# Six small stages of a fused decoder kernel, written out step by step instead of in loops

## The edit

The six stages are written out without `Fori`, every step's instructions in line with constant semaphore values, and in another order:

- mlp: PE's order is up(i), transposes of step i+1, down(i-1). The hidden products go to banks 0 to 3, the output alternates between banks 6 and 7, `z_t` and `y_t` alternate as transposed input. DVE works two steps ahead with `z` and handles the tail of step i-2. In L0_mlp1 the gain and the offset move from DVE to POOL, and the next tail's adds wait for them (`tail_done`).
- single: PE transposes rows of `x` directly (the copy to `z` goes), two steps ahead, after `rows_done` of these four rows. k's bias moves from DVE to ACT. The probabilities are not multiplied by the inverse sum; the inverse is applied when the output is added, one `scalar_tensor_tensor` a row. The context has two buffers of its own with two semaphores; probabilities and v have two buffers. ACT's order in a step is: transposed probabilities of i-1, k and q of i+1, `z_t` of i+2, exponential of i.
- cosine: PE transposes `x` directly; the two products that make q_cos and q_sin move from DVE to POOL, where they stand behind the eight indirect DMAs and the two root computations of a step.

```diff
@@ pe_experts
+            front(0)
+            for i in range(MLP_STEPS + 1):
+                if i < MLP_STEPS:
+                    up(i)
+                if i + 1 < MLP_STEPS:
+                    front(i + 1)
+                if i:
+                    down(i - 1)
@@ dve_experts
+            def tail_add(i):
+                eng.wait_ge(sem["y_ps"], after["y_ps"](0, i + 1))
+                if p["store"] == "a":
+                    eng.wait_ge(sem["tail_done"], after["tail_done"](0, i))
+                dve_tail_add(eng, l, i, psum[6 + i % 2][:, :].rearrange("p (t c) -> p t c", t=4))
...
+            for i in range(MLP_STEPS + 2):
+                if i == MLP_STEPS + 1:
+                    dve_early_front(eng, l + 1)
+                if i + 2 < MLP_STEPS:
+                    dve_front_stats(eng, l, i + 2)
+                if i >= 2:
+                    tail_add(i - 2)
+                    dve_tail_stats(eng, l, i - 2)
+                if i + 2 < MLP_STEPS:
+                    dve_front_norm(eng, l, i + 2)
+                if i >= 2:
+                    dve_tail_norm(eng, l, i - 2)
@@ pool_experts
+            for i in range(MLP_STEPS + 2):
+                if i == MLP_STEPS + 1:
+                    pool_early_front(eng, l + 1)
+                if i + 2 < MLP_STEPS:
+                    pool_front_rstd(eng, l, i + 2)
+                if i >= 2:
+                    pool_tail_rstd(eng, l, i - 2)
+                    if p["store"] == "a":
+                        tail_affine(i - 2)
@@ pe_single
+            for i in range(SINGLE_STEPS + 1):
+                if i < SINGLE_STEPS:
+                    scores(i)
+                if i:
+                    transposed_probs(i - 1)
+                if i + 1 < SINGLE_STEPS:
+                    project_qk(i + 1)
+                if i + 2 < SINGLE_STEPS:
+                    transposed_x(i + 2)
+                if i:
+                    values(i - 1)
+                if i + 1 < SINGLE_STEPS:
+                    project_v(i + 1)
@@ dve_single
+            for i in range(SINGLE_STEPS + 2):
+                if i < SINGLE_STEPS:
+                    shift(i)
...
+                if i >= 2:
+                    tail_add(i - 2)
+                    dve_tail_stats(eng, l, i - 2)
+                if i + 1 < SINGLE_STEPS:
+                    v_out(i + 1)
+                if i < SINGLE_STEPS:
+                    sums(i)
+                if i >= 2:
+                    dve_tail_norm(eng, l, i - 2)
@@ pool_cosine
+            q_weights(0)
+            for i in range(COSINE_STEPS + 1):
+                if late_before(l) and i < GROUPS:
+                    pool_gather(eng, l - 1, GROUPS + i, range(0, 2))
+                if i:
+                    pool_tail_rstd(eng, l, i - 1)
...
+                if late_before(l) and i < GROUPS:
+                    pool_gather(eng, l - 1, GROUPS + i, range(2, 4))
+                if late_before(l) and 1 <= i < 1 + GROUPS:
+                    pool_late_rstd(eng, l - 1, GROUPS + i - 1)
+                if i + 1 < COSINE_STEPS:
+                    q_weights(i + 1)
```

More of the change, by code:

```diff
@@ L2183, in _ @@
                            .then_inc(ring, 16)
+                elif p["kind"] == "single":
+                    b = SingleBuffers()
+                    for j in range(steps):
+                        if j == 2:
+                            spare_block(l)
+                        if j >= 2:
+                            eng.wait_ge(sem["v_ps"], after["v_ps"](0, j - 1))
+                        eng.dma_start(b.ctx[0:CTX, j % 2, :], ctx_t[:, j * BANK:(j + 1) * BANK])\
+                           .then_inc(sem[f"ctx_in{j % 2}"], 16)
                 elif p["ctx"]:
@@ L2451, in expert_chunks @@
[L2451 to L2459, removed]
+                self.h = arena[:, 0:2 * 4 * BANK].rearrange("p (b c n) -> p b c n", b=2, c=4)
+                self.zt = (z_t, y_t)
+        MLP_STEPS = batch // 4
@@ L2476, in up @@
[L2476 to L2520, removed]
-                    front(i + 1)
-                down(i, ne - 1)
@@ L2524, in pe_experts @@
[L2524 to L2552, removed]
-                        ins = eng.activation(b.exps[:, :, 0:8], b.shifted[:, :, 0:8], ACT.Exp)
-                        if p["shared"]:
-                            ins = eng.activation(b.exps[:, :, 8:9], b.logits[:, :, 8:9], ACT.Exp,
-                                                 scale=-1.0)
-                        ins.then_inc(sem["route_exp"], 1)
-                if more:
-                    front(i + 1)
-            run_steps(eng, batch // 4, front, body)
@@ L2931, in body @@
                 ins.then_inc(sem["o_ps"], 1)
-                if more:
-                    front(i + 1)
-            run_steps(eng, batch // 4, first, body)
+            transposed_x(0)
+            project(0)
+            transposed_x(1)
+            for i in range(COSINE_STEPS):
+                states(i)
+                if i + 1 < COSINE_STEPS:
+                    project(i + 1)
+                if i + 2 < COSINE_STEPS:
+                    transposed_x(i + 2)
+                output(i)
         def act_cosine(eng, l):
```

596 lines of the change are left out of this document (254 added, 342 removed).

## The computation

```python
x = _layernorm(x + _L0_attn_ref(...));  x = _layernorm(x + _L0_xattn_ref(x, ctx_512, ...));  x = _layernorm(x + _L0_ffn_ref(...))
x = _layernorm(x + _L1_attn_ref(...));  x = _layernorm(x + _L1_xattn_ref(x, ctx_512, ...));  x = _layernorm(x + _L1_ffn_ref(...))
x = _layernorm(x + _L2_attn_ref(...));  x = _layernorm(x + _L2_xattn_ref(x, ctx_512, ...));  x = _layernorm(x + _L2_ffn_ref(...))
x = _layernorm(x + _L3_attn_ref(...));  x = _layernorm(x + _L3_xattn_ref(x, ctx_512, ...));  x = _layernorm(x + _L3_ffn_ref(...))
# mlp (inside L0_xattn twice, inside L1_attn once): h = gelu(ln(y) @ W1 + b1);  y + h @ W2 + b2
# L2_xattn, L3_xattn: q = x Wq + bq, k = ctx Wk + bk, v = ctx Wv + bv;  softmax(q k^T) v     (one head)
# L3_attn: qn = relu(q), kn = relu(k), each times cos and sin of the position;
#          out = q_cos (k_cos^T v) + q_sin (k_sin^T v), head by head
```

## Where the time went without the edit

| | |
|---|---|
| median of 3 runs | 4016.25 us (4009.55 to 4018.53) |
| profiled execution | 4017.27 us, span 4015.5 us |
| busy: PE, PEld, DVE, ACT, POOL | 76%, 58%, 55%, 37%, 31% of the span |
| granted TensorE clock over the span | 0.873 of full speed |

### Profiler output for the unedited kernel

How to read it: one execution, slowest core, us unless ns; L and a number is a source line. 1 busy time by engine, 2 the same in 40 slices (tenths; PEclk the granted TensorE clock), 3 DMA queues, 4 the chain that set the end, 5 groups by cost and what they waited for, 6 DMA issues and landing times. The chain is left out here.

```text
span 4015.5 us, 88331 instructions
## 1 busy us (share of the span) xinstructions
PE 3064.1 (76%) x33512; PEld 2325.3 (58%) x33512; DVE 2227.3 (55%) x6269; ACT 1478.7 (37%) x2818; POOL 1263.6 (31%) x1353
## 2 busy tenths in 40 slices
PE   6887998699875877887799955888998558665472
PEld 4665776577653765665566644656775446543361
DVE  3555776588753343644577762347765533655333
ACT  2332443344331432343365522336664124212130
POOL 3553222100015122422133443226432332412424
PEclk9997999899987978999799967989997668877686
DMA  6000000000001220000100001210001012100122
GB/s 228 3 3 9 2 2 13 8 6 6 6 27 46 72 57 18 13 3 23 51 11 9 9 31 56 61 42 20 2 1 37 24 54 74 45 30 20 56 80 62
DMA packets 135417, 132.48 MB, mean 33 GB/s; under 512 B 25728, under 2 KB 113792, under 8 KB 134016
## 3 DMA queue, kind: packets, MB, share of 16 engines
q1 hardware_dynamic: 118656, 93.60, 7.3%
q0 software_dynamic: 16384, 33.59, 2.8%
HBM read 69.45 MB, written 57.67 MB: 32 GB/s over the span
## 5 line engine op out<-in xcount | busy, mean ns | idle before, releaser
L1625 DVE TENSOR_REDUCE arena<-banks 128x16 f32<-128x2048 f32 x128 | 289.5, 2262 | 304.9 <-PE banks L1406 293.0
L736 PE MATMUL banks<-weights,arena 128*128 x1120 | 350.7, 434 | 0.2
L2125 POOL TENSOR_TENSOR arena<-arena 128x1024 f32<-128x1024 f32 x128 | 249.5, 1956 | 292.4 <-DVE arena L2083 292.3
L1602 ACT ACTIVATE arena<-banks 128x1024 f32<-128x1024 f32 x256 | 248.1, 1021 | 194.5 <-PE banks L1424 191.5
L1635 DVE RECIPROCAL arena<-banks 128x256 f32<-128x256 f32 x128 | 223.5, 1749 | 131.1 <-PE banks L1465 70.6
L950 POOL DMA_INDIRECT a_state<-yd,a_state x192 | 187.8, 978 | 325.2 <-DMA yd<-a_state 271.1
L846 ACT ACTIVATE arena<-banks 128x256 f32<-128x256 f32 (+2 forms) x320 | 124.3, 388 | 439.0 <-PE banks L736 290.5
L757 PE MATMUL banks<-weights,arena 128*128 (+2 forms) x1440 | 233.9, 293 | 55.8 <-issue 22.2
L2372 POOL TENSOR_TENSOR t_var_eps<-t_meanvar,eps 128x2 f32<-128x2 f32 (+1 forms) x132 | 26.3, 199 | 792.3 <-DVE t_meanvar L2363 792.3
L1176 DVE TENSOR_TENSOR arena<-arena,banks 128x176 f32<-128x176 f32 (+2 forms) x240 | 102.4, 427 | 270.8 <-ACT arena L846 219.9
L2249 POOL TENSOR_TENSOR var_eps<-meanvar,eps 128x4 f32<-128x4 f32 (+1 forms) x80 | 16.1, 201 | 720.4 <-DVE meanvar L2227 700.3
(11 more groups left out here) (297 smaller groups left out, 7308.1 us busy)
## 6 DMA issues: line engine op xcount, KB each, us to landing
arena<-xd SPq DMA_DIRECT2D x320, 64.0 KB
xd<-zeros SPq DMA_DIRECT2D x4, 4352.0 KB, 28.2
yd<-a_state SPq DMA_DIRECT2D x120, 128.0 KB
yd<-arena SPq DMA_DIRECT2D x40, 128.0 KB
weights<-in_w_L_ffn SPq DMA_DIRECT2D x1, 4372.5 KB, 13.0
weights<-in_w_L_ffn SPq DMA_DIRECT2D x1, 3076.0 KB, 10.5
xd<-x_state,arena POOLq DMA_INDIRECT x192
a_state<-yd,a_state POOLq DMA_INDIRECT x192
```

Of the source, the lines that this page charges most:

```text
L736: ins = eng.matmul(dst, b.xt[:, k % 2, :], w[:, bass.ds(at + n * inner, inner)], start=True, stop=True)
L1602: eng.activation(b.p[:, n % 2, gs, :, :], b.s[:, gs, :, :], ACT.Exp, scale=p["scale"])\
L1625: eng.tensor_reduce(b.max[:, n % 2, :].rearrange("p (g s) -> p g s", g=4)[:, :, 0:4], b.s[:, :, :, :], AX_X, ALU.max).then_inc(sem["s_max" ...
L2125: eng.tensor_tensor(probs, probs, bcast(b.rec[:, n % 2, hs], 2, P), ALU.mult)\
```

## Forecast, written ahead of the run

Untouched looped stages were taken as bound by a chain round the engines once a step, at a lowered clock. Gains of 64.5 (mlps), 63.7 (crosses) and 21 (L3_attn) make 149: 4017 to 3868, 3867 as median; 8-in-10 range 3832 to 3932.

## On the chip

The edit saved 3.7% of the run time.

The changed kernel takes 3863.31 us (median of 4 runs, 3858.8 to 3866.2) against 4017.39 for the kernel before on the same chip: a ratio of 0.9629, 95% interval 0.9605 to 0.9653. The prediction was 3867. The profiled execution has a span of 3857.1 us against 4015.5, so the two traces differ by 158.4 us.

A forecast was written before the change was run, and what follows sets the result against it.

The forecast's parts named there:

- the wait: mlps: PE waits 2.85 us a step for `z`; a whole step of lead removes it, leaving PE steps of 7.6.
- the tail's ring through POOL: L0_mlp1: adds, statistics, root, product and POOL's gain and offset make 8.5 us a step, ending that stage; 16.0 gained.
- these two stages go at PE's pace: L0_mlp2 and L1_mlp: PE's 7.6 us a step bounds, DVE catching up before L0_mlp2's last output; 27.5 and 21.0 gained.
- the starts: mlps: first output 12.8 us after the first up; slow start costs 1.7 in L0_mlp2, low clock about 2.6 in L1_mlp.
- a slow step that did not come: Crosses: small gaps on PE cost one low-clock step, 5.4 us (12.2 - 6.8), taken off in each stage.
- the first rival: Crosses: the low clock stays, steps are PE's 12.2 us, L2_cross gains 11 and L3_cross 7; 3930 us total; chance 0.17.
- POOL is the bound over the first steps: L3_attn: gathers, roots and q's products make POOL's step 14.9 us for four steps, bringing it to 3525.
- the rest is DVE's, about 7 us a step: L3_attn after POOL's four gathering steps: DVE sets the pace and the last add ends at 3550; 21 gained in the stage.
- A wait that the sum left out: L0_mlp1 and L3_attn: POOL products could wait for DVE instructions, some 0.7 us a step, 9 in all; not in the sum.
- The sign of a clock of 0.97 in the mlps and 0.85 in the crosses: Expected in the changed profile: PEclk 0.97 or more in the mlps and over 0.85 in the crosses.
- The rival of closed rings: A single `z`, `res` or `z_t` keeps steps in line, only starts and hidden table loads change: about 4005 us; chance 0.05.
- that of the low clock everywhere: All six stages get 1.2 GHz, mlps cost 15.1 us a step: 4114 us, slower than before; chance 0.04.

The follow-up runs named there:

- experiment 1: Changed kernel with the mlps still written out but in the loops' old order, up(i), transposes(i+1), down(i): 3913.24 us, 0.9737 of the kernel before.
- experiment 5: Changed kernel with two tail buffers in L0_mlp1 and the next stage's first root issued ahead of POOL's step 6 products: 3855.50 us, 0.9594.
- experiment 2: Changed kernel with both crosses without their lag, probabilities transposed and multiplied with v inside step i: 3944.38 us, 0.9821 of the kernel before.
- experiment 3: The kernel with crosses without their lag, plus eight unused transposes of x a step in PE's gaps: 3899.51 us, 0.9721 of the kernel before.
- experiment 4: Changed kernel with, in the crosses, k projected twice on PE (0.9630) or, separately, v's output written twice on DVE (0.9625).
- experiment 6: Changed kernel with q's two products taken off POOL in L3_attn, DVE scaling the output halves as it adds them: 3852.82 us, 0.9598.

## Review

### Why the prediction came out right

**mlps: the wait right, the bound right in two of three (71.2 gained, forecast 64.5).** The lead takes the wait away (experiment 1), PE follows itself at 7.45 (forecast 7.6), and in L0_mlp1 the tail's ring through POOL decides at 8.45 (forecast 8.5, experiment 5). POOL's wide product takes 1.09 there, 0.98 was assumed. The last adds stand behind POOL's pair as forecast: 10.7 us after the adds before them (735.66 to 746.35), 2.2 more than a step. In L0_mlp2 "these two stages go at PE's pace" failed: DVE's first adds follow each other at 8.0 and then 6.8 us, the sizes of the forecast, but DVE does not catch up. PE's last products end at 1146.57, and the last row group's first add comes at 1149.79 (shown above):

```profile
1139.26 7.31 PE L2483 MATMUL banks<-weights,arena 128*128 128x128 f32 x64
```

It still gains more than forecast, and so does L1_mlp, 3.8 us each: the seven steps take 51.0 and 50.3 us instead of 53.2, and the starts were put 1.6 and 0.9 too long.

**Crosses: the bound right, its size too long, and a slow step that did not come (80.7 gained, forecast 63.7).** The clock was granted, so the first rival fell; experiments 2 and 3 show that it was granted early because PE has no gaps. DVE sets the step as forecast (experiment 4), at 6.35 us and not 6.8. It is busy 18.33 of 18.97 us in three such steps: 6.1 a step where the sum had 5.8, and 0.2 instead of 0.9 for the hand-overs. PE's step is 6.05 where the sum had 6.5, for without gaps its blocks follow each other closer than taken (scores 3018.11, transposes 3019.11, k 3019.64, q 3020.69, x 3021.65, values 3022.09, v 3023.07, scores 3024.16). So PE runs ahead of DVE, and the step at the low clock, taken off for small gaps on PE, did not come. Five steps of 0.45 and that slow one are 7.7 us a stage; 9.3 and 7.7 came. The start makes the difference: the first row product comes 25.6 us after the last add before in L2_cross and 27.2 in L3_cross. What the low clock costs a step is in experiment 2: 13.95 where the first rival had 12.2; that experiment has the chain too, which the rival left out.

**L3_attn: the mechanism right while it gathers, the steps behind it mis-sized (11.4 gained, forecast 21).** POOL is the bound over the first steps: its last gather ends 63.0 us after the stage's first product (3410.08), forecast 67.1 from the same point (3525 less 3457.9). The products cost 1.25 to 1.31, between the bounds and above 0.98. What failed is "the rest is DVE's, about 7 us a step". These are the first add of row group 3 and those of the next three:

```profile
3409.57 0.68 DVE L2355 TENSOR_TENSOR res<-banks,x_state 128x512 f32<-128x512 f32 x1
...
3423.76 0.68 DVE L2355 TENSOR_TENSOR res<-banks,x_state 128x512 f32<-128x512 f32 x1
...
3436.11 0.68 DVE L2355 TENSOR_TENSOR res<-banks,x_state 128x512 f32<-128x512 f32 x1
...
3443.84 0.68 DVE L2355 TENSOR_TENSOR res<-banks,x_state 128x512 f32<-128x512 f32 x1
```

With the last add at 3448.41, shown above, the first two steps take 14.2 and 12.35 us, and only the last two are short (7.7 and 4.6). When POOL has issued its last gather, DVE has still to sum and normalise gathered rows of the stage before. The first of these steps is DVE's: it is busy 12.87 of 14.19 us. In the second DVE is busy only 7.44, about the forecast's 7, and the rest is a chain that the sum left out:

```profile
3426.88 0.66 PE L2765 MATMUL banks<-consts,x_state 128*128 128x128 f32 x4 [3.89 <-DVE x_state L985]
...
3432.79 0.69 DVE L2854 TENSOR_TENSOR arena<-banks,consts 128x512 f32<-128x512 f32 x1 [4.32 <-PE banks L2785]
```

PE's transposes of the last row group wait for the last rows that DVE normalises, the output and the state products stand behind them in PE's order, and DVE waits 4.32 us for those. From the last gather to the last add 39 us were left where the sum had 25.

**A wait that the sum left out.** In L3_attn, timeline:

```profile
3380.16 1.25 POOL L2886 TENSOR_TENSOR arena<-arena,consts 128x512 f32<-128x512 f32 x1
3380.24 1.32 DVE L985 SCALAR_TENSOR_TENSOR x_state<-a_state 128x128 f32<-128x128 f32 x1
3381.38 1.31 POOL L2887 TENSOR_TENSOR arena<-arena,consts 128x512 f32<-128x512 f32 x1
3381.49 1.87 DVE L985 SCALAR_TENSOR_TENSOR x_state<-a_state 128x128 f32<-128x128 f32 x3
...
3420.90 1.28 POOL L2887 TENSOR_TENSOR arena<-arena,consts 128x512 f32<-128x512 f32 x1
3421.05 0.68 DVE L2855 TENSOR_TENSOR arena<-banks,consts 128x512 f32<-128x512 f32 x1
...
3425.70 0.35 DVE L985 SCALAR_TENSOR_TENSOR x_state<-a_state 128x128 f32<-128x128 f32 x1
...
3439.52 1.27 DVE L2417 TENSOR_SCALAR x_state<-res,t_meanvar,t_rstd 128x128 f32<-128x128 f32 x1 [1.40 <-issue]
```

DVE's instruction with all its inputs in SBUF takes 1.32 beside POOL's first product, and three more 1.87 beside the second; without these products (at 3425.70 in the same execution, and in experiment 6) they take 0.35 and 0.87. DVE's product from a bank, at 3421.05, is not touched. The Trainium skill's page SBUF — State Buffer ("Who interferes with whom") has the two contend when DVE has two SBUF inputs and POOL reads SBUF, and not when DVE has at most one and is outside its 2-port modes. The rows of L985 and L2855 agree with it. The normalising product at 3439.52 has one tensor of SBUF and two columns as input and is hit all the same, 1.27 where it takes 0.34 alone; in which mode it ran no row shows. It is about 2 us of DVE in each of four steps, all paid by DVE; POOL's products take 1.25 to 1.31 whether DVE is beside them or not. Two of the four steps lie behind the last gather, the 14.2 and the 7.7, so up to 3.9 us of the time there may be this wait: an estimate from these rows. In L0_mlp1 it costs nothing: beside POOL's pair DVE has statistics there, and then waits for POOL anyway.

**The other terms.** There is one table load a stage, as said; that the removed ones were worth nothing is not shown (experiment 1 leaves 9 us in two stages open). The untouched stages differ by 4.9 us, inside the 10 that were allowed. The sign of a clock of 0.97 in the mlps and 0.85 in the crosses was missed as a mean over the stage (0.89 in L0_mlp1, 0.96 in L1_mlp, 0.84 and 0.81), for the ends of the stages were not counted in it; in between it is 1.00. The rival of closed rings is refuted by the changed trace, in which the wait for `z` is gone, and by experiment 1, which closes one of them and loses 50 us; that of the low clock everywhere by the windows after (0.81 to 1.00).

### What to carry to other kernels

The crosses lost twice by their chain: by the waits, and by the TensorE clock, which stayed at 1.2 GHz for much of the stage while there were gaps. Ask of a pipeline first whether it leaves TensorE without gaps, then price its steps at the full clock; a little useless work in the gaps tells in one run how much of a stage is the clock. An engine that is busy all of a step need not set the pace: look for the one whose instructions follow each other without idle time to the end of the stage. When a bound is lifted, work out the steps behind it from everything that still stands in them, the neighbour stage's leftovers and the waits for them too.

### What was not expected

The same straight code of a cross attention ran at 13.95 us a step in one stage and at 8.57 in the other within one execution (experiment 2): in L2_cross the clock rose after three steps, in L3_cross it stayed low but for 3.4 us. And 64 useless products in each made the two stages 36 us shorter together (97.2 and 122.9 to 92.0 each). POOL's product of 128x512 takes 1.09 us in L0_mlp1 and 1.25 to 1.31 in L3_attn, beside a busy DVE or not; why is open.
